# Scaling the rows of two attention heads on GpSimd: one tensor product with broadcast shares in place of two scalings by a pointer

### What is the reference?

```python
qkv = (data @ W_qkv + b_qkv)          # 8 batches x 512 x (3 x 1024)
scores = einsum('nqhd,nkhd->nhqk', q, k)
attention = softmax(scores / sqrt(64), axis=3)
out = einsum('nhql,nlhd->nqhd', attention, v).reshape(n, l, 1024)
return out @ W_out + b_out
```

### What does the change do?

One product for both heads.

The twelve buffers of one head become six of two heads, in the same memory. One `tensor_tensor` multiplies 128x2x512 elements by the two shares of each row, which are read with a step of zero along the 512 columns. The semaphore `scaled` then counts pairs of heads, where it counted heads. TensorE waits for both heads of a tile before and after the change.

```diff
-        by_query = [carve(SEQ) for _ in range(4)] + [nc.alloc_sbuf_tensor_at(
-            f"by_query{i}", [P, SEQ], fp32, offset=stack_at[2] + 4 * SEQ * i)[:, :] for i in range(8)]
-        N_ROWS = len(by_query)
+        by_query = [carve(HEADS[1], SEQ) for _ in range(2)] + [nc.alloc_sbuf_tensor_at(
+            f"by_query{i}", [P, HEADS[1], SEQ], fp32, offset=stack_at[2] + 4 * HEADS[1] * SEQ * i) for i in range(4)]
+        N_ROWS = len(by_query) * HEADS[1]
...
-                        pe.wait_ge(scaled, at + HEADS[1])
+                        pe.wait_ge(scaled, at // HEADS[1] + 1)
...
-                    for h in range(HEADS[1]):
-                        rows = by_query[(at * HEADS[1] + h) % N_ROWS]
-                        G_.tensor_scalar(rows, rows, row_share[n % 2][:, qt, h:h + 1], None, ALU.mult).then_inc(scaled, 1)
+                    rows = by_query[at % len(by_query)]
+                    G_.tensor_tensor(rows[:, :, :], rows[:, :, :], row_share[n % 2][:, qt, :].unsqueeze(2).to_broadcast(
+                        [P, HEADS[1], SEQ]), ALU.mult).then_inc(scaled, 1)
                     yield
```

More of the change, by code:

```diff
@@ L983, in turns @@
                                 part, cols = slice(half * HALF, (half + 1) * HALF), slice(kt * P, (kt + 1) * P)
-                                ins = T_.matmul(bk[:, i * HALF:(i + 1) * HALF], by_query[(at + h) % N_ROWS][part, cols],
+                                ins = T_.matmul(bk[:, i * HALF:(i + 1) * HALF], by_query[at // HEADS[1] % len(by_query)][part, h, cols],
                                                 ident[part, part], is_transpose=True, tile_position=(half * HALF, 0))
@@ L1379, in exps @@
                     act.wait_ge(peaked, i + 1)
-                    S_.activation(by_query[i % N_ROWS], psum[:, bank[key], :], ACT.Exp, bias=peak[n % 2][:, qt, h:h + 1],
+                    S_.activation(by_query[i // HEADS[1] % len(by_query)][:, h, :], psum[:, bank[key], :], ACT.Exp, bias=peak[n % 2][:, qt, h:h + 1],
                                   accum_out=row_sum[n % 2][:, qt, h:h + 1]).then_inc(released[bank[key]], 1)
```

### What does the profiler show before the change?

How to read it: one execution, slowest core, us unless ns; L and a number is a source line. 1 busy time by engine, 2 the same in 40 slices (tenths; PEclk the granted TensorE clock), 3 DMA queues, 4 the chain that set the end, 5 groups by cost and what they waited for, 6 DMA issues and landing times. The chain is left out here.

```text
span 2967.0 us, 53680 instructions
## 1 busy us (share of the span) xinstructions
PE 2662.9 (90%) x19444; PEld 1854.4 (63%) x19444; DVE 1997.3 (67%) x4630; ACT 1941.4 (65%) x4045; POOL 2063.0 (70%) x1668
## 2 busy tenths in 40 slices
PE   7999999999999999998997486999999999998376
PEld 6996565656565665656886385565565665665276
DVE  5667777777777777775776643767677677676632
ACT  5665767777767777676775144878778778777133
POOL 0003989898989889894110285989889889889067
PEclk9999999999999999999998697999999999999588
DMA  3014545444544454440001143000000000000033
GB/s 103 1 58 117 124 109 124 113 117 113 127 108 118 112 122 108 114 102 15 19 16 47 60 85 51 1 2 9 8 2 9 9 2 9 8 2 9 29 84 53
DMA packets 144661, 179.34 MB, mean 60 GB/s; under 512 B 30547, under 2 KB 74128, under 8 KB 143888
## 3 DMA queue, kind: packets, MB, share of 16 engines
q1 hardware_dynamic: 130320, 165.20, 22.0%
q0 software_dynamic: 14080, 10.73, 2.7%
HBM read 56.51 MB, written 17.72 MB: 25 GB/s over the span
## 5 line engine op out<-in xcount | busy, mean ns | idle before, releaser
L2062 POOL TENSOR_TENSOR arena<-arena 128x512 f32<-128x512 f32 x768 | 963.7, 1287 | 187.9 <-ACT arena L1364 172.7
L1673 DVE TENSOR_REDUCE top<-psum 128x1 f32<-128x512 f32 x1024 | 643.5, 677 | 72.9 <-PE psum L932 72.4
L932 PE MATMUL psum<-stack 96*128 96x512 f32 (+1 forms) x2048 | 628.6, 427 | 16.7 <-ACT arena L1364 9.6
L1364 ACT ACTIVATE arena<-psum 128x512 f32<-128x512 f32 x1024 | 564.2, 602 | 100.5 <-PE psum L932 98.2
L2074 POOL TENSOR_SCALAR by_query<-by_query,row_tables 128x512 f32<-128x512 f32 x340 | 527.3, 1569 | 44.7 <-DVE row_tables L1679 43.3
L1003 PE MATMUL psum<-arena,values 128*32 128x512 f32 (+1 forms) x3072 | 482.4, 600 | 4.4 <-ACT arena L1364 3.4
L932 PEld LDWEIGHTS psum<-stack 96*128 96x128 f32 (+1 forms) x2048 | 345.6, 191 | 197.9 <-DVE top L1673 85.7
L1671 DVE TENSOR_REDUCE row_tables<-psum 128x1 f32<-128x512 f32 x512 | 339.9, 682 | 45.8 <-PE psum L940 44.9
L1003 PEld LDWEIGHTS psum<-arena,values 128*32 128x32 f32 (+1 forms) x3072 | 128.7, 119 | 278.7 <-issue 269.3
L2074 POOL TENSOR_SCALAR arena<-arena,row_tables 128x512 f32<-128x512 f32 x172 | 267.4, 1571 | 46.1 <-DVE row_tables L1679 45.4
L2031 POOL TENSOR_SCALAR rstd<-mv 128x4 f32<-128x4 f32 x56 | 13.2, 236 | 409.6 <-DVE mv L1537 407.1
(11 more groups left out here) (202 smaller groups left out, 4718.6 us busy)
## 6 DMA issues: line engine op xcount, KB each, us to landing
stack<-halves SPq DMA_DIRECT2D x768, 128.0 KB, 2.3
qk_ring<-qk_split SPq DMA_DIRECT2D x64, 256.0 KB, 2.9
v_ring<-v_split SPq DMA_DIRECT2D x32, 256.0 KB, 3.0
tokens<-xn SPq DMA_DIRECT2D x16, 256.0 KB, 2.4
arena<-in_wg SPq DMA_DIRECT2D x16, 256.0 KB, 3.0
arena<-in_wu SPq DMA_DIRECT2D x16, 256.0 KB, 3.4
arena<-in_wd SPq DMA_DIRECT2D x16, 256.0 KB, 3.0
wqkv<-in_w_qkv SPq DMA_DIRECT2D x2, 1536.0 KB, 9.3
```

The costliest lines, as they stand in the source:

```text
L932: return T_.matmul(bk, st[0:k, side, h, cols], st[0:k, 1 - side, h, :], start=True, stop=True)
L1364: S_.activation(prob[tile % N_PROB][:, h, :], psum[:, bank[key], :], ACT.Exp, scale=scale).then_inc(released[bank[key]], 1)
L1673: give(V_.reduce_max(top[i][:, j:j + 1], psum[:, bank[key], :], AX.X), key)
L2062: ins = G_.tensor_tensor(to[:, h, :], old[:, h, :], prob[tile % N_PROB][:, h, :], ALU.add)
```

### How fast was the old version?

| What | Value |
|---|---|
| Median of 3 runs | 2975.75 us (2974.71 to 2978.07) |
| The profiled execution | 2968.92 us, span 2967.0 us |
| PE busy over the span | 2662.9 us (90%) |
| GpSimd (POOL) busy over the span | 2063.0 us (70%) |
| ScalarE (ACT) busy over the span | 1941.4 us (65%) |
| VectorE (DVE) busy over the span | 1997.3 us (67%) |
| GpSimd scaling rows (L2074) | from 1842.4 us to 2738.4 us |

### What was predicted before the run?

TensorE and GpSimd were taken to share the limit in the second attention. TensorE's 23.7 us of waits for the scaling and a few us of its other waits, together about 28 us, gave 2948 us, range 2925 to 2975 us.

### Faster or slower?

The kernel needs nearly the same time, 0.38% less.

The changed kernel takes 2965.63 us (median of 6 runs, 2962.01 to 2967.29) against 2976.84 us before (6 runs, 2974.71 to 2978.22). The ratio is 0.9962, 95% interval 0.9949 to 0.9975: faster by 11.2 us, or 0.38%.

The account below looks back on a forecast made before the run.

Parts of the forecast that it names:

- The side: Whole kernel: the change makes it faster; chance 0.80 for faster by over 0.2%.
- the relief: GpSimd in the second attention: about 146 us less work, only a small part of it on the path.
- The cost of the product: GpSimd's scaling of two heads: 2.57 us as two 1287 ns products of 128x512, against 3.14 us for two scalings.
- the wait sum: TensorE's direct waits for the scaling in the second attention: 15.8 + 7.9 = 23.7 us of 898 us, expected as gain.
- 4 us of the rest: TensorE's other idle time in the second attention: a few us more, from waits that follow late turns; together about 28 us.
- setting the pace in stretches: Second attention: GpSimd, busy 177.7 and 186.5 of 200 us, sets the pace in stretches, TensorE in the rest.
- The other side: Product's broadcast operand read slower: 3.4 us a pair, 67 us more GpSimd work, about 3020 us; slower by over 0.2%: 0.12.

### Why was the prediction wrong in its size?

**The main cause of what was measured.** The whole change gives 11.2 us (2976.84 to 2965.63 us), where 28 us were forecast (2948 us). The stage runs as 64 groups, eight to a batch. Before the change the two scalings delayed the kernel almost only in the fourth of the eight groups of a batch, from the second batch on, and at the very end: the fourth groups lasted 13.65 to 15.26 us before and 13.05 us after, the last group 12.20 and 9.95 us. With the product used in 9 of 64 groups, there alone, and the old scalings in the other 55, the kernel took 0.9966 of the time before (interval 0.9954 to 0.9977), against 0.9962 with the product everywhere, and from the first group's weighing of the values to the last one's it took 873.46 us, 0.3 us more than with the product everywhere.

**The side was right, and for the reason given.** It was forecast that the product would be shorter than two scalings, that the buffers and the turns lose nothing by it, and that only a small part of the relief lies on the path. The relief was 308.5 us and the gain 11.2 us, 3.6% of it.

**The cost of the product was mis-sized, and it did not matter.** Two plain products of 128x512 had been taken as the price, 2.57 us for a pair; the product took 1.90 us. A plain second operand of 128x1024 in its place made it 2.38 us, and the kernel still took 0.9960 of the time before, as against 0.9962. With nearly the whole scaling gone (8 of 512 columns scaled, 0.22 us) the groups kept their 13.05 us and only the last became shorter, from 9.95 to 7.71 us. From 2.38 us a pair down, the cost of scaling has left the path but for the last group and 0.1 us in an eighth group.

The Trainium skill's page "GPSIMD Engine Reference", section "3.1 Elementwise — side-by-side cycle accounting", gives about 2.6 cycles an element for a `tensor_tensor` of two inputs; at the 1.2 GHz of its section "1. Specifications" that is 2.17 ns, an estimate from the page. The rows here agree for full operands: from a sum of 128x512 to the product of 128x1024 it is 2383 - 1287 = 1096 ns for another 512 elements, 2.14 ns each. With the broadcast operand they give (1900 - 1045) / 512 = 1.67 ns each, below it.

**The step that failed is the wait sum.** All 23.7 us that TensorE was read to wait for the scaling were taken as recoverable, and 4 us of the rest on top, 28 us in all. The waits for GpSimd did go, from 26.0 us (the 23.7 us and the wait of the last turn, which the forecast's window had left out) to 2.5 us. But the waits of the turns for ScalarE's copies rose from 9.9 to 19.9 us. At the second group of a batch both kernels wait 0.49 us before the same turn, before the change by the name of the scaling and after it by that of ScalarE, and both groups last 13.05 us. A wait is put down to whichever came last: with two engines ready within a fraction of a microsecond of each other, removing the named one frees only the distance to the next. What a group got shorter by was 0.6 to 0.7 us in a fourth group without a drop of the clock, 0.1 us in an eighth, and 2.25 us in the last, where no other work stands behind the scaling. The kernel with the product in nine groups shows it most directly: TensorE still waited 11.3 us for the old scalings of the other 55 groups, and its stage took only 0.3 us more than that of the full change.

**The forecast looked at averages where the loss was local.** GpSimd was busy for nine tenths of the stage, and from that it was read as setting the pace in stretches. It kept up in most groups (12.55 us of scaling in 13.05 us), and fell behind where 1.95 us of statistics came between two scalings. The fourth group of the first batch has no statistics in it and lasted 13.04 us. No run moved the statistics, so their part is read from the trace. With ScalarE's copy of the turned tiles cut to a quarter of its columns and GpSimd left as it was, most of the groups of 13.05 us sped up to 12.8 or 12.9 us, and the kernel to 0.9985 of the time before, though the waits named after the scaling rose from 26.0 to 32.6 us: GpSimd at 12.55 us was not what held them at 13.05 us.

**The other side did not come.** It had been priced at 3.4 us a pair for a slow broadcast operand. The broadcast operand was faster than a full one, 1.90 against 2.38 us, so no run came near it. The 3020 us named for that case were not added up from its 67 us of further GpSimd work, and no run tests them.

**A part that the forecast did not have.** Two of seven fourth groups lasted 15.2 us in place of 13.7 us, as the granted clock dropped to 1.2 GHz in them after the wait (0.87 and 0.89 in those windows, 1.00 in the others). That is 3.1 us of the 10.6 us by which the profiled stage became shorter. In the five other kernels that had a product in their fourth groups, and in the changed one, no fourth group had such a drop. In the kernel with the old scalings and the shortened copy one of seven had it, after a wait of 1.8 us. Each kernel was profiled once, so how often it comes is not known. Why two of seven dropped after the same wait is open.

What also stays open is which part of ScalarE's chain binds in the groups of 13.05 us. Beside the product, its copy of the turned tiles, 0.32 us shorter each, gave 0.24 us in such a group, but the wait that vanished was that for the copy of the values, and 20.7 us of waits named after the shortened copy stayed.

### What carries over to other kernels?

Before the time of a named wait is counted as gain, look at what else comes ready just before it, and set the pace of each repeating group, not the busy share of the stage, against the engine's work in it. Here 48 of the 63 distances from one group to the next did not change, and the profile before showed it: a group with a wait for the scaling in it lasted 13.05 us, and so did its neighbour without one. Where the gain sits in few places, the change in those places alone gives it.

### What did the runs show of the hardware?

On GpSimd the scaling that takes its one share a row by a pointer was the slow way: 1569 ns for 128x512, against 1045 ns for a product with the same share broadcast and 1287 ns for a sum of two full tiles. The Trainium skill's "GPSIMD Engine Reference", section "4.1 Engine selection", calls operations of one input roughly line-rate and those of two about twice as slow as on VectorE; in this case the one-input form was the slower of the two on GpSimd, and the measurement decides.

Products with a broadcast operand took 221 ns for 128x16, 1045 ns for 128x512 and 1900 ns for 128x1024, so merging two of 128x512 saved 190 ns.

The faster GpSimd instructions did not slow the other engines' instructions: the maxima (L1671) took 682 ns before and after, the exponentials (L1380) 688 ns, and ScalarE's copies (L1393) 592 and 591 ns.
